# Expert loop of a fused block: slots of 32 rows, four abreast, with weights from three places

### What does this kernel compute?

```python
def _L0_ffn_ref(hidden_states, gate_w, shared_gate_w, shared_up_w, shared_down_w,
                routed_gate_w, routed_up_w, routed_down_w):
    x = hidden_states.reshape(-1, h)
    shared_out = _swiglu(x, shared_gate_w, shared_up_w, shared_down_w)
    logits = x @ gate_w
    topk_ids = jnp.argmax(logits, axis=-1)
    topk_val = jnp.max(logits, axis=-1)
    xs = x * jax.nn.sigmoid(topk_val)[:, None]
    tokens_per_expert = jnp.zeros((E,), jnp.int32).at[topk_ids].add(1)
    order = jnp.argsort(topk_ids)
    sorted_x = xs[order]
    g = _grouped_mm(sorted_x, routed_gate_w, tokens_per_expert)
    u = _grouped_mm(sorted_x, routed_up_w, tokens_per_expert)
    d = _grouped_mm(jax.nn.silu(g) * u, routed_down_w, tokens_per_expert)
    return (shared_out + d[jnp.argsort(order)]).reshape(b, s, h)
```

### Which lines change?

The slots become 32 rows, and 96 of them replace 64, so that a step still holds 128 rows but there are 24 steps in place of 32. Four matmuls of 32 rows stand side by side. The first slot's weights are read from the kept experts, the second's from a copy that ScalarE makes of them, the third's from a copy that VectorE makes, and the fourth's come from HBM into a ring of six. The copies are made two steps ahead, in rings of four. Some scratch buffers now share memory to make room.

```diff
-SLOT_ROWS = 64
-SLOTS = 64
+SLOT_ROWS = 32
+SLOTS = 96
+SIDE = P // SLOT_ROWS
...
-        f_w = [carve(WROW) for _ in range(8)]
+        f_w = [carve(WROW) for _ in range(6)]
+        f_slot_cmp = arena[:, used[0]:used[0] + SLOTS * EXPERTS]
+        f_w_act, f_w_dve = ([carve(WROW) for _ in range(4)] for _ in range(2))
...
+            def side_weights(s, at, n):
+                return (experts[:, bass.ds(expert_at[s] + at, n)], f_w_act[s % 4][:, at:at + n],
+                        f_w_dve[s % 4][:, at:at + n], f_w[s % 6][:, at:at + n])
...
             def gate_up(s):
                 done(pe, "gxt", s + 1)
-                pe.matmul(bank[2 + s % 2][0:64, :], f_gxt[s % 2][:, 0:64], experts[:, bass.ds(expert_at[s], 2 * INNER)],
-                          start=True, stop=True)
-                pe.wait_ge(w_slot[s % 8], 16 * (RUNS // 8 * k + s // 8 + 1))
-                pe.matmul(bank[2 + s % 2][64:P, :], f_gxt[s % 2][:, 64:P], f_w[s % 8][:, 0:2 * INNER],
-                          start=True, stop=True).then_inc(t["gu"], 1)
+                done(pe, "w_act", s + 1)
+                done(pe, "w_dve", s + 1)
+                pe.wait_ge(w_slot[s % 6], 16 * (RUNS // 6 * k + s // 6 + 1))
+                for j, weights in enumerate(side_weights(s, 0, 2 * INNER)):
+                    rows = slice(SLOT_ROWS * j, SLOT_ROWS * j + SLOT_ROWS)
+                    mm = pe.matmul(bank[2 + s % 2][rows, :], f_gxt[s % 2][:, rows], weights, start=True, stop=True)
+                mm.then_inc(t["gu"], 1)
...
                 for half in range(2):
...
+                    for j, weights in enumerate(side_weights(s, 2 * INNER + half * C, C)):
+                        rows = slice(half * P + SLOT_ROWS * j, half * P + SLOT_ROWS * j + SLOT_ROWS)
+                        mm = pe.matmul(bank[6 + s % 2][SLOT_ROWS * j:SLOT_ROWS * j + SLOT_ROWS, 0:C], f_sht[s % 2][:, rows],
+                                       weights, start=(half == 0), stop=(half == 1))
...
+            def copy_weights(s):
+                done(act, "y", s - 3)
+                at = act.value_load(f_slot_at[0:1, SIDE * s + 1:SIDE * s + 2], min_val=0, max_val=(EXPERTS - 1) * WROW)
+                act.activation(f_w_act[s % 4], experts[:, bass.ds(at, WROW)], ACT.Copy).then_inc(t["w_act"], 1)
+
+            done(act, "rows", 1)
+            act.wait_ge(loaded_experts, 16 * EXPERT_LOADS)
+            for s in range(2):
+                copy_weights(s)
             for s in range(-1, RUNS + 2):
                 if s + 1 < RUNS:
                     copy_in(s + 1)
+                if 0 <= s and s + 2 < RUNS:
+                    copy_weights(s + 2)
                 if 0 <= s < RUNS:
                     gate(s)
...
+            def copy_weights(s):
+                done(dve, "y", s - 3)
+                at = dve.value_load(f_slot_at[0:1, SIDE * s + 2:SIDE * s + 3], min_val=0, max_val=(EXPERTS - 1) * WROW)
+                dve.tensor_copy(f_w_dve[s % 4], experts[:, bass.ds(at, WROW)]).then_inc(t["w_dve"], 1)
...
             for s in range(0, RUNS + 1):
                 if s >= 1:
                     copy_h(s - 1)
                 if s < RUNS:
                     product(s)
+                if s + 2 < RUNS:
+                    copy_weights(s + 2)
```

More of the change, by code:

```diff
@@ L50 @@
 ROUNDER = 2.0 ** 23
-assert SLOTS >= TOK // SLOT_ROWS + EXPERTS - 1 and RUNS % 4 == 0
+assert SLOTS >= TOK // SLOT_ROWS + EXPERTS - 1 and RUNS % 8 == 0
 CONST = {}
@@ L677, in hybrid_block @@
         f_tiles, f_first, f_upto_slot, f_ones = (carve(EXPERTS) for _ in range(4))
-        f_slot_cmp = carve(SLOTS * EXPERTS)
         f_slot_row, f_place_row = carve(SLOTS), carve(TILES)
@@ L683, in hybrid_block @@
         f_gxt = [carve(P) for _ in range(2)]
-        f_sg = [carve(INNER) for _ in range(2)]
-        f_sh = [carve(INNER) for _ in range(2)]
-        f_sht = [carve(INNER) for _ in range(2)]
+        f_sg, f_sh = ([a[:, i * INNER:i * INNER + INNER] for i in range(2)] for a in f_gated)
+        f_sht = [f_h[0][:, i * INNER:i * INNER + INNER] for i in range(2)]
         f_gy = [carve(C) for _ in range(4)]
-        f_w = [carve(WROW) for _ in range(8)]
+        f_w = [carve(WROW) for _ in range(6)]
+        f_slot_cmp = arena[:, used[0]:used[0] + SLOTS * EXPERTS]
+        f_w_act, f_w_dve = ([carve(WROW) for _ in range(4)] for _ in range(2))
         assert used[0] <= BACK_AT, used[0]
@@ L693, in hybrid_block @@
         signals = ("ids xn xt xt_copied logits best scored scaled counts rank placed rows shared gated h y_shared down "
-                   "gx_t gxt gu sg sh sh_t sht y y_copied to").split()
+                   "gx_t gxt gu sg sh sh_t sht y y_copied to w_act w_dve").split()
         t = {n: sem("f_" + n) for n in signals}
@@ L701, in hybrid_block @@
         scattered, returned = sem("f_scattered"), [sem(f"f_returned{j}") for j in range(4)]
-        slot_in, w_slot = [sem(f"f_slot_in{j}") for j in range(8)], [sem(f"f_w_slot{j}") for j in range(8)]
+        slot_in, w_slot = [sem(f"f_slot_in{j}") for j in range(8)], [sem(f"f_w_slot{j}") for j in range(6)]
         def f_pe(pe, k):
@@ L754, in find @@
             def find(s):
-                expert_at[s] = pe.value_load(f_slot_at[0:1, 2 * s:2 * s + 1], min_val=0, max_val=(EXPERTS - 1) * WROW)
+                expert_at[s] = pe.value_load(f_slot_at[0:1, SIDE * s:SIDE * s + 1], min_val=0, max_val=(EXPERTS - 1) * WROW)
+            def side_weights(s, at, n):
+                return (experts[:, bass.ds(expert_at[s] + at, n)], f_w_act[s % 4][:, at:at + n],
+                        f_w_dve[s % 4][:, at:at + n], f_w[s % 6][:, at:at + n])
             def turn_in(s):
@@ L778, in down @@
                 done(pe, "y_copied", s - 1)
-                w_down = experts[:, bass.ds(expert_at[s] + 2 * INNER, 2 * C)]
                 for half in range(2):
[L781 to L785, removed]
+                    for j, weights in enumerate(side_weights(s, 2 * INNER + half * C, C)):
+                        rows = slice(half * P + SLOT_ROWS * j, half * P + SLOT_ROWS * j + SLOT_ROWS)
+                        mm = pe.matmul(bank[6 + s % 2][SLOT_ROWS * j:SLOT_ROWS * j + SLOT_ROWS, 0:C], f_sht[s % 2][:, rows],
+                                       weights, start=(half == 0), stop=(half == 1))
                 mm.then_inc(t["y"], 1)
@@ L945, in copy_h @@
                 dve.tensor_copy(f_sht[s % 2], bank[4 + s % 2][:, 0:INNER]).then_inc(t["sht"], 1)
+            def copy_weights(s):
+                done(dve, "y", s - 3)
+                at = dve.value_load(f_slot_at[0:1, SIDE * s + 2:SIDE * s + 3], min_val=0, max_val=(EXPERTS - 1) * WROW)
+                dve.tensor_copy(f_w_dve[s % 4], experts[:, bass.ds(at, WROW)]).then_inc(t["w_dve"], 1)
+            done(dve, "rows", 1)
+            dve.wait_ge(loaded_experts, 16 * EXPERT_LOADS)
+            for s in range(2):
+                copy_weights(s)
             for s in range(0, RUNS + 1):
@@ L1001, in weights @@
             def weights(s):
-                done(sp, "y", s - 7)
-                at = sp.value_load(f_slot_at[0:1, 2 * s + 1:2 * s + 2], min_val=0, max_val=(EXPERTS - 1) * WROW)
-                sp.dma_start(f_w[s % 8], w["experts"][:, bass.ds(at, WROW)]).then_inc(w_slot[s % 8], 16)
+                done(sp, "y", s - 5)
+                at = sp.value_load(f_slot_at[0:1, SIDE * s + 3:SIDE * s + 4], min_val=0, max_val=(EXPERTS - 1) * WROW)
+                sp.dma_start(f_w[s % 6], w["experts"][:, bass.ds(at, WROW)]).then_inc(w_slot[s % 6], 16)
             def fetch(s):
@@ L1011, in f_sp @@
             done(sp, "rows", 1)
-            for s in range(8):
+            for s in range(6):
                 weights(s)
@@ L1016, in f_sp @@
                 fetch(s)
-            for s in range(8, RUNS):
-                fetch(s)
+            for s in range(6, RUNS):
+                if s + 2 < RUNS:
+                    fetch(s + 2)
                 weights(s)
```

### What does the profiler show before the change?

How to read it: one execution, slowest core, us unless ns; L and a number is a source line. 1 busy time by engine, 2 the same in 40 slices (tenths; PEclk the granted TensorE clock), 3 DMA queues, 4 the chain that set the end, 5 groups by cost and what they waited for, 6 DMA issues and landing times.

```text
span 765.6 us, 16696 instructions
## 1 busy us (share of the span) xinstructions
PE 580.8 (76%) x6608; PEld 343.4 (45%) x6608; DVE 420.8 (55%) x683; ACT 262.9 (34%) x533; POOL 262.9 (34%) x271
## 2 busy tenths in 40 slices
PE   0868667425858995159999999999999446659992
PEld 0213313125434552126666776666777343434551
DVE  1278777757713332733666555666555677523332
ACT  3333322112113442035554544544444102014440
POOL 1278765711542664130112111111111222624662
PEclk9989788655779998569999999999999756979996
DMA  5999300000263992100000000000000000536964
GB/s 150 420 312 95 36 1 0 0 0 1 65 184 103 276 274 85 40 1 23 15 17 16 16 19 27 16 16 16 16 16 10 2 0 0 162 87 181 280 213 128
DMA packets 52812, 63.55 MB, mean 83 GB/s; under 512 B 13632, under 2 KB 41088, under 8 KB 51712
## 3 DMA queue, kind: packets, MB, share of 16 engines
q1 hardware_dynamic: 49664, 56.17, 26.5%
q0 software_dynamic: 3072, 6.31, 2.3%
HBM read 50.88 MB, written 11.58 MB: 82 GB/s over the span
## 4 chain that ended last, share of the span: by engine, by line
PE 63%; DVE 17%; issue 7%; POOL 6%; ACT 2%; DMA 2%; another core or an unknown queue 1%; SPq 1%; DVEq 0%; POOLq 0%; ACTq 0%
PE psum L1147 12%; PE psum L763 8%; PE psum L1157 6%; PE psum L1218 4%; PE psum L1192 4%; PE psum L1176 4%; PE psum L781 3%; PE psum L773 3%; DVE arena L597 2%; PE psum L740 2%; PE psum L732 2%; POOL arena L510 2%; PE psum L1208 2%; PE psum L253 2%; PE psum L1200 2%
## 5 line engine op out<-in xcount | busy, mean ns | idle before, releaser
L1380 POOL TENSOR_TENSOR arena<-arena 128x1024 f32<-128x1024 f32 x16 | 37.8, 2361 | 240.3 <-DVE arena L1345 240.3
L1270 ACT ACTIVATE arena<-psum 128x512 f32<-128x512 f32 x144 | 85.7, 596 | 63.0 <-PE psum L1147 50.3
L1147 PE MATMUL psum<-arena 128*128 128x512 f32 x192 | 96.1, 638 | 7.3 <-issue 6.5
L991 POOL DMA_INDIRECT y_tok<-arena,to x64 | 62.5, 976 | 73.8 <-issue 39.8
L763 PE MATMUL psum<-experts,arena 128*64 x128 | 68.6, 618 | 0.0
L766 PE MATMUL psum<-arena 128*64 128x512 f32 x128 | 68.6, 618 | 0.0
L945 DVE COPY arena<-psum 128x256 f32<-128x256 f32 x64 | 27.2, 425 | 73.9 <-issue 41.6
L1330 DVE TENSOR_REDUCE arena<-psum 128x16 f32<-128x1024 f32 (+1 forms) x32 | 30.6, 958 | 59.4 <-PE psum L1176 58.8
L510 POOL TENSOR_TENSOR arena<-arena 128x512 f32<-128x512 f32 x32 | 52.4, 1658 | 29.1 <-DVE arena L597 29.1
L1353 DVE TENSOR_TENSOR x_tok<-x_tok,psum 128x512 f32<-128x512 f32 x32 | 22.0, 687 | 58.0 <-PE psum L1218 58.0
L597 DVE TENSOR_TENSOR_SCAN arena<-arena 128x512 f32<-128x512 f32 x32 | 53.0, 1700 | 0.0
(11 more groups left out here) (188 smaller groups left out, 1134.3 us busy)
## 6 DMA issues: line engine op xcount, KB each, us to landing
arena<-in_experts SPq DMA_DIRECT2D x64, 384.0 KB
experts<-in_experts SPq DMA_DIRECT2D x8, 1536.0 KB, 19.2
arena<-sorted_x SPq DMA_DIRECT2D x64, 64.5 KB
sorted_x<-zeros SPq DMA_DIRECT2D x2, 2048.0 KB, 26.4
arena<-in_w_qkv SPq DMA_DIRECT2D x16, 192.0 KB, 3.1
arena<-y_tok SPq DMA_DIRECT2D x8, 256.0 KB, 3.8
y_tok<-arena,to POOLq DMA_INDIRECT x64
arena<-in_w_out SPq DMA_DIRECT2D x16, 64.0 KB, 2.3
```

Source lines behind the costliest of these rows:

```text
L991: pool.indirect_dma_start(out=y_tok, out_offset=bass.IndirectOffsetOnAxis(ap=f_to[:, s:s + 1], axis=0), in_=f_gy[s % 4], in_offset=None).t ...
L1147: pe.matmul(ring("in", n, j)[:, :], b_w[n % 2][:, which * P:which * P + P], x, start=True, stop=True)\
L1270: act.activation(dst, src, ACT.Copy, scale=scale).then_inc(h["drained"], 1)
```

### How fast was the old version?

| | before |
|---|---|
| time, median of three runs | 770.63 us |
| the profiled execution's own time | 767.41 us |
| its span | 765.6 us |
| PE busy | 580.8 us (76%) |
| DVE busy | 420.8 us (55%) |
| ACT busy | 262.9 us (34%) |
| POOL busy | 262.9 us (34%) |
| HBM read, written | 50.88 MB, 11.58 MB |

### What was expected?

The prediction took both expert loops to set the end, with ScalarE the new limit: 11.2 us saved a stage, less 2.3 and 0.8 us, nets 8.1 us, 16 us in both, from 770.6 to 754 us (range 742 to 769).

### Faster or slower?

The kernel now needs 1.9% more time.

The change made the kernel slower: 780.06 us (median of ten runs, 772.29 to 784.3) against 768.04 us for the kernel before. The ratio is 1.0194, with a 95% interval of 1.0139 to 1.0249; it is taken from fast runs alone and so is not the quotient of the two medians. The profiled execution took 779.86 us, with a span of 778.1 us.

A forecast was written before the change was run, and what follows sets the result against it.

The forecast's parts named there:

- Eight steps fewer: In each of the two expert loops, eight of 32 steps go, at 1.92 us each, saving 15.4 us.
- forecast of 50.4 us: In each expert loop, 24 steps at 2.1 us take 50.4 us, 11.2 us less than before.
- TensorE's time for a step holds: In the expert loops, four 32-row matmuls pass as many columns as two of 64, so 1.92 us a step stays.
- ScalarE becomes the tight engine: In the expert loops, ScalarE's 0.94 us, a 0.84 us copy, register load and waits make a 2.1 us step.
- a way to end slower: In the expert loops, ScalarE's copy ahead of SiLU stretches a step to 2.7 us; kernel about 783 us, chance 0.13.
- The larger slot table: In each stage, growing from 2,048 to 3,072 elements lengthens two VectorE operations by half, adding 2.3 us.
- The first copies ahead of the loop: Before each expert loop, the first weight copies add about 0.8 us.
- GpSimd's pace holds: In the expert loops, GpSimd's time for a step, with its scatter of 0.98 us, stays as before.

### Why was the prediction wrong?

Forecast: 754 us, in a range of 742 to 769 us. Measured: 780.06 us, 1.9% slower than before (ratio 1.0194).

The main cause is a wait on ScalarE. Its weight copy for two steps ahead goes to a ring of four buffers, so it has to wait for the down projection of two steps earlier, which TensorE does after the gate and up of the current step. The copy stands in front of the SiLU of that same gate and up, so SiLU waits too: in the trace after, gate and up end at 744.80 us and SiLU starts at 747.81 us, because ScalarE sits idle for 3.18 us up to 747.06 us and then makes the copy. With the copy moved behind SiLU, and nothing else changed, the kernel took 758.3 us, 22 us less; a ring of five in the old order gave 760.39 us.

The second cause makes that wait longer. With four matmuls of 32 rows abreast, the end of the down projection reaches the other engines up to 1.15 us later than TensorE's records say. With two halves of 64 rows in place of four quarters (the middle 64 rows of a step then multiply with another slot's weights), and the copy still in the wrong place, the lateness was gone and the kernel took 769.6 us. With both undone it took 741.83 us, 38 us less than the change. The two expert loops, which take 142.4 us together after the change and 128.9 us before it, show the shares better than the times, which scatter by 12 us and more: moving the copy took 28.0 us off them, halves took 20.2 us, and both took 40.2 us. So the two account for the loss and more, and they overlap by 8 us, because ScalarE's wait ends with just that late end.

Point by point:

- **Eight steps fewer, worth 15.4 us a loop at 1.92 us a step: right, once the causes were undone.** With both out of the way a step took 1.92 us in the chain again (2.00 us on average) and a loop 51 us, 13 us less than before. That a loop of 51 us lies next to the forecast of 50.4 us is luck: there TensorE set the pace for most of the loop, and the forecast had ScalarE set it.
- **TensorE's time for a step holds with four abreast: wrong.** I counted columns. Gate and up did hold (1.06 us for eight records, 1.01 to 1.08 us in halves), but with the copy in the right place and both copies cut to 32 columns, a step still took 2.40 us, all of it TensorE in the chain, and the down projections were signalled 2.41 us apart. In the first steps of that loop the records are 1.91 us apart and the signals already 2.48 us, which suggests that the work in quarters takes longer than its records say; no run here shows where in the step.
- **ScalarE becomes the tight engine at 2.1 us a step, by adding up its operations: the step that failed.** The copy was sized right (0.846 us against 0.84 us). But a step is not a sum of one engine's work when an operation in the middle waits for another engine. The measured step was 2.81 us, and cutting ScalarE's copy to 32 columns gave only 9 us of the 38. The forecast also named a way to end slower, in which the copy's wait stretches the ring to 2.7 us a step and the kernel to 783 us; that mechanism is what happened, but it had a chance of 0.13 and no part in the sum. That 783 us lies close to the 780.06 us measured is in part luck: it had the loops grow by 3.2 us each and the setup by 3.1 us, and the loops grew by 7.3 and 6.2 us and the setup by nothing. The late end, which lengthens the ring, was in neither.
- **The larger slot table costs 2.3 us a stage: the size was right, its place was not.** Its two operations grew from 2.28 and 2.29 us to 3.35 us each, but from their start to the start of the second loop it is 34.7 us before and 34.4 us after, so other waits took the extra time in. The first copies ahead of the loop did not show either: the first loop began 1 us earlier.
- **GpSimd's pace holds: not quite, and without effect.** Its scatters slowed from 0.98 to 1.12 us, but the engine waited for others by then.
- **TensorE's granted clock, which the forecast left out, does not explain the loss.** It was 1.00 of 2.4 GHz in the second loop before and 0.95 in the one after, where it fell to 1.2 GHz for short stretches (0.71 from 720.5 to 723.5 us, 0.56 from 755.5 to 758.5 us), each time after TensorE had waited 1.1 us, though not after every such wait. The chain of the kernel after shows two steps with the first of these stretches in them:

```profile
721.19 1.45 PE psum L773 x8
...
727.29 1.07 PE psum L773 x8
```

They took 727.29 - 721.19 = 6.10 us, as long as the two steps at full clock from 743.74 to 749.84 us. With the copy behind SiLU, and with two halves as well, the clock was 1.00 over the whole second loop.

### What carries over to other kernels?

When work is put on an engine that has time to spare, look at what it waits for and what stands behind it in that engine's order; an operation with a wait on a later stage goes behind the operation that the earlier stages need, or gets a ring deep enough that its wait is over before it comes up. Close the ring on paper: follow one step's data around all engines and divide by the number of steps in flight, and compare that with the busiest engine's sum; the larger of the two is the pace. And when matmuls are cut into narrower column tiles, check the time at which their end is signalled, not only the records' lengths.

### What did the runs show of the hardware that was not expected?

**The end of matmuls in four quarters comes late.** With ScalarE's copy behind SiLU and both engines' copies cut to 32 columns, the increment behind sixteen matmul records of 32 rows by 128 columns came 1.12 to 1.15 us after the last record's end, in nearly every step of the second loop. It built up over the first three steps (0.04, 0.62, 1.15 us), while gate and up with 512 columns were signalled 0.04 us after their records. In halves of 64 rows the kernel before shows none of it: ScalarE's copy of the result began 0.04 to 0.05 us after the record's end in all 64 steps. With the changed kernel in halves and its copy behind SiLU, ten of the 30 increments in the trace were 0.08 to 0.47 us late, so the width is not the only thing that counts. The Trainium skill, "TensorEngine Tiling (Array Packing)", section Key Properties, says that different tiles can load weights and multiply in parallel; by that, quarters would cost no more than halves, and here they did (2.40 us a step against 1.92 us). The Trainium skill, "TensorE: Matmul & The Clock Gate", section The mechanism (under Part 3), says that weight loads overlap with running matmuls only between different row groups, and also lets a load into the background weight buffer go ahead. Four column tiles share all rows, so by the first of these their loads would stand in line. The lateness with sixteen short matmuls fits that, but the halves load the same way and were on time in most steps, so no run here settles it.

**VectorE's copies slow GpSimd.** With VectorE's copies of 768 columns, GpSimd's scatter instruction took 1.12 us and its cast 0.283 us; with copies of 32 columns they took 0.976 and 0.201 us, as before the change. The Trainium skill, "SBUF — State Buffer", section SBUF: two separate sides, says that a float32 copy within SBUF on VectorE locks GpSimd out of a port that they share, so that it cannot write its transfers' descriptors. The runs agree, with 0.15 us a scatter as the price here.
